# The last phase of a two-layer graph network: the residual add and half of the normalisation on another engine

### What is the reference?

```
def _layernorm(x, axis=-1, eps=1e-05):
    m = jnp.mean(x, axis=axis, keepdims=True)
    v = jnp.var(x, axis=axis, keepdims=True)
    return (x - m) / jnp.sqrt(v + eps)
...
            o_s = agg_s @ lin2_ws * a * _inv(S_MID)
            o_v = jnp.einsum('nci,cd->ndi', agg_v, lin2_wv) * a[:, :, None] * _inv(V_MID)
            pre_s = sc_s + o_s
            pre_v = sc_v + o_v
            scalars = jax.nn.silu(pre_s[:, :64])
            gates = jax.nn.sigmoid(pre_s[:, 64:96])
            gated = gates[:, :, None] * pre_v
            return jnp.concatenate([scalars, gated.reshape(n, 3 * V_OUT)], axis=-1)
...
    x = _layernorm(x + _L1_gnn_ref(x, node_vec1, src, dst, ...), axis=-1)
```

### Which lines change?

The residual add moves from VectorE to POOL. Of the normalisations, ScalarE keeps the even tiles, and POOL takes the odd ones; each counts on a semaphore of its own, and a store waits for both. There are four batches in place of six, and the four transfers of own rows are cut at tiles 1, 8 and 25 in place of 5, 15 and 30. The semaphore of the constant for the square root is folded into that of the reciprocals. A store also waits for the transfers that brought its tiles.

```diff
@@ -1110,9 +1110,9 @@
 
         O1 = V3 + S1
         RING, BANKS = 6, 8
-        BATCHES = (0, 10, 20, 30, 40, 46, NT)
+        BATCHES = (0, 16, 32, 46, NT)
         DEVIATIONS, RECIPROCALS, SHIFTS, NORMS = 5, 6, 7, 8
-        CHUNKS = (0, 5, 15, 30, NT)
+        CHUNKS = (0, 1, 8, 25, NT)
         STORES = (0, 5, 10, 15, 20, 25, 30, 35, 40, 45, 48, NT)
         self_rows = sb("self", [P, NT, O1])
         pre = [sb(f"pre{b}", [P, O1]) for b in range(RING)]
@@ -1124,9 +1124,10 @@
         ps = [ctx.enter_context(nc.psum_tensor(f"f_ps{b}", [P, 512], F32)) for b in range(BANKS)]
 
         self_in = [sem(f"self_in{c}") for c in range(len(CHUNKS) - 1)]
-        agg_mm, pre_ready, acted, gated, y_done, statted, momented, eps_made, dev_done, rs_done, shift_done, normed, stored = (
-            sem(n) for n in ("agg_mm", "pre_ready", "acted", "gated", "y_done", "statted", "momented", "eps_made",
-                             "dev_done", "rs_done", "shift_done", "normed", "stored"))
+        agg_mm, pre_ready, acted, gated, y_done, statted, momented, dev_done, rs_done, shift_done, stored = (
+            sem(n) for n in ("agg_mm", "pre_ready", "acted", "gated", "y_done", "statted", "momented",
+                             "dev_done", "rs_done", "shift_done", "stored"))
+        normed_even, normed_odd = sem("normed_even"), sem("normed_odd")
         block = ctx.enter_context(nc.Block())
 
         @block.sync
@@ -1138,7 +1139,11 @@
                 sp.dma_start(self_rows[:, a:b, :], rows("self1", a, b)).then_inc(self_in[c], 16)
             for c in range(len(STORES) - 1):
                 a, b = STORES[c], STORES[c + 1]
-                sp.wait_ge(normed, b)
+                sp.wait_ge(normed_even, (b + 1) // 2)
+                sp.wait_ge(normed_odd, b // 2)
+                for k in range(len(CHUNKS) - 1):
+                    if a <= CHUNKS[k] < b:
+                        sp.wait_ge(self_in[k], 16)
                 sp.dma_start(rows("out", a, b), self_rows[:, a:b, 0:D]).then_inc(stored, 16)
             sp.wait_ge(stored, 16 * (len(STORES) - 1))
 
@@ -1168,20 +1173,40 @@
             def normalize(n, b):
                 act.wait_ge(shift_done, b + 1)
                 nc.scalar.activation(halves(self_rows[:, n, 0:D]), features(nodes[:, n, :]), ACT.Identity, bias=shift[:, n:n + 1],
-                                     scale=rs[:, n:n + 1]).then_inc(normed, 1)
-            act.wait_ge(eps_made, 1)
+                                     scale=rs[:, n:n + 1]).then_inc(normed_even, 1)
+            act.wait_ge(rs_done, 1)
             normalized = 0
             for turn in range(NT + NORMS):
                 if turn < NT:
                     gates(turn)
                 if turn - DEVIATIONS in BATCHES[1:]:
                     deviations(BATCHES.index(turn - DEVIATIONS) - 1)
-                for _ in range(2):
-                    b = sum(end <= normalized for end in BATCHES[1:])
-                    if normalized < NT and BATCHES[b + 1] + NORMS <= turn:
-                        normalize(normalized, b)
-                        normalized += 1
-            for n in range(normalized, NT):
+                b = sum(end <= normalized for end in BATCHES[1:])
+                if normalized < NT and BATCHES[b + 1] + NORMS <= turn:
+                    normalize(normalized, b)
+                    normalized += 2
+            for n in range(normalized, NT, 2):
+                normalize(n, sum(end <= n for end in BATCHES[1:]))
+
+        @block.gpsimd
+        def _(pool):
+            def residual(n):
+                pool.wait_ge(gated, n + 1)
+                row = features(nodes[:, n, :])
+                nc.gpsimd.tensor_tensor(row, row, halves(post[n % RING][:, :]), ALU.add).then_inc(y_done, 1)
+
+            def normalize(n, b):
+                pool.wait_ge(shift_done, b + 1)
+                nc.gpsimd.tensor_scalar(halves(self_rows[:, n, 0:D]), features(nodes[:, n, :]), rs[:, n:n + 1], shift[:, n:n + 1],
+                                        ALU.mult, ALU.add).then_inc(normed_odd, 1)
+            normalized = 1
+            for turn in range(NT):
+                residual(turn)
+                b = sum(end <= normalized for end in BATCHES[1:])
+                if normalized < NT and BATCHES[b + 1] + NORMS <= turn:
+                    normalize(normalized, b)
+                    normalized += 2
+            for n in range(normalized, NT, 2):
                 normalize(n, sum(end <= n for end in BATCHES[1:]))
 
         @block.vector
@@ -1201,13 +1226,9 @@
                     in0=tanh[n % RING][:, :].unsqueeze(1).broadcast_to([P, 3, V]), scalar=1.0,
                     in1=pre[n % RING][:, 0:V3].rearrange("p (c n) -> p c n", n=V), op0=ALU.add, op1=ALU.mult).then_inc(gated, 1)
 
-            def residual(n):
-                dve.wait_ge(gated, n + 1)
-                row = features(nodes[:, n, :])
-                nc.vector.tensor_tensor(row, row, halves(post[n % RING][:, :]), ALU.add).then_inc(y_done, 1)
-
             def statistics(n):
                 dve.wait_ge(y_done, n + 1)
+                at_least(dve, momented, n - 2)
                 nc.vector.bn_stats(stats[n % 3][:, :], features(nodes[:, n, :])).then_inc(statted, 1)
 
             def moments(n):
@@ -1221,17 +1242,15 @@
 
             def shifts(b):
                 of = slice(BATCHES[b], BATCHES[b + 1])
-                dve.wait_ge(rs_done, b + 1)
+                dve.wait_ge(rs_done, b + 2)
                 nc.vector.scalar_tensor_tensor(out=shift[:, of], in0=moments_of[:, of, 0], scalar=-1.0, in1=rs[:, of],
                                                op0=ALU.mult, op1=ALU.mult).then_inc(shift_done, 1)
-            nc.vector.memset(eps[:, :], EPS).then_inc(eps_made, 1)
+            nc.vector.memset(eps[:, :], EPS).then_inc(rs_done, 1)
             for turn in range(NT + SHIFTS + 1):
                 if turn < NT:
                     before_gates(turn)
                 if 2 <= turn < NT + 2:
                     gate(turn - 2)
-                if 3 <= turn < NT + 3:
-                    residual(turn - 3)
                 if 4 <= turn < NT + 4:
                     statistics(turn - 4)
                 if 5 <= turn < NT + 5:
```

### What does the profiler show before the change?

How to read it: one execution, slowest core, us unless ns; L and a number is a source line. 1 busy time by engine, 2 the same in 40 slices (tenths; PEclk the granted TensorE clock), 3 DMA queues, 4 the chain that set the end, 5 groups by cost and what they waited for, 6 DMA issues and landing times. The chain is left out here.

```text
span 4096.9 us, 243934 instructions
## 1 busy us (share of the span) xinstructions
PE 3362.3 (82%) x91130; PEld 2559.1 (62%) x91131; DVE 2368.0 (58%) x6475; ACT 2923.1 (71%) x12105; POOL 2971.5 (73%) x3164
## 2 busy tenths in 40 slices
PE   8888888888878788777888888888878888888787
PEld 6666666666655565555766666666656666666566
DVE  6555555555544544444556666666666666666667
ACT  6666666666666666666478777777778777777776
POOL 5777777777777777777457777777777777777771
PEclk9999999999999999999999999999999999999998
DMA  5333333333333333333244444444443333333333
GB/s 158 85 85 85 87 86 85 85 85 87 75 75 75 75 75 74 75 74 74 88 121 110 107 106 110 108 109 110 107 108 99 95 96 98 96 96 98 96 95 113
DMA packets 373392, 385.54 MB, mean 94 GB/s; under 512 B 178129, under 2 KB 295029, under 8 KB 373022
## 3 DMA queue, kind: packets, MB, share of 16 engines
q0 software_dynamic: 148512, 253.66, 24.9%
q1 hardware_dynamic: 223312, 127.42, 11.8%
q10 hardware_dynamic: 1296, 1.91, 0.2%
HBM read 356.30 MB, written 23.76 MB: 93 GB/s over the span
## 5 line engine op out<-in xcount | busy, mean ns | idle before, releaser
L634 POOL DMA_INDIRECT e_rows<-scratch_table,k_index x3094 | 2924.6, 945 | 989.0 <-issue 846.0
L659 ACT ACTIVATE e_match<-e_match,e_attr 128x40 f32<-128x40 f32 x10976 | 2480.1, 316 | 143.9 <-DMA e_attr<-in_edge_attr 141.3
L695 PE MATMUL e_sum<-e_match,e_msg 128*32 128x40 f32 (+1 forms) x81536 | 1505.9, 216 | 585.2 <-DVE e_msg L900 297.3
L695 PEld LDWEIGHTS e_sum<-e_match,e_msg 128*32 128x32 f32 x81536 | 1313.4, 111 | 948.0 <-DVE e_msg L900 360.8
L892 DVE TENSOR_TENSOR e_msg<-e_w,e_rows 128x512 f32<-128x512 f32 x784 | 541.9, 691 | 1606.3 <-DMA e_rows<-scratch_table,k_index 1558.0
L652 ACT ACTIVATE e_hidden<-e_h 100x512 f32<-100x512 f32 (+1 forms) x784 | 384.0, 490 | 918.9 <-PE e_h L675 907.4
L688 PE MATMUL e_w<-k_fc,e_hidden 100*128 100x192 f32 (+1 forms) x6272 | 1026.2, 366 | 0.5 <-issue 0.5
L688 PEld LDWEIGHTS e_w<-k_fc,e_hidden 100*128 100x128 f32 (+1 forms) x6272 | 806.8, 189 | 347.2 <-issue 329.2
L675 PE MATMUL e_h<-e_inputs,k_fc 128*100 128x512 f32 (+1 forms) x1568 | 707.9, 533 | 116.3 <-issue 60.1
L895 DVE TENSOR_TENSOR e_msg<-e_w,e_rows 128x384 f32<-128x384 f32 x784 | 428.8, 547 | 0.0
L897 DVE TENSOR_TENSOR e_msg<-e_w,e_rows 128x384 f32<-128x384 f32 x784 | 428.7, 547 | 0.0
(11 more groups left out here) (131 smaller groups left out, 1017.9 us busy)
## 6 DMA issues: line engine op xcount, KB each, us to landing
e_kept_rows<-scratch_table SPq DMA_DIRECT2D x4096, 0.6 KB
e_inputs<-in_inputs SPq DMA_DIRECT2D x196, 256.0 KB
e_rows<-scratch_table,k_index POOLq DMA_INDIRECT x3094
e_attr<-in_edge_attr SPq DMA_DIRECT2D x392, 24.0 KB
e_inputs<-in_inputs SPq DMA_DIRECT2D x196, 40.0 KB
e_xb<-in_xT SPq DMA_DIRECT2D x50, 128.0 KB
scratch_yT<-m_yT SPq DMA_DIRECT2D x10, 640.0 KB, 4.4
e_xb<-scratch_yT SPq DMA_DIRECT2D x50, 128.0 KB
```

The source lines that it names most:

```text
L634: pool.indirect_dma_start(out=rows[j][:, t, :], out_offset=None, in_=table_dram, in_offset=bass.IndirectOffsetOnAxis(ap=index[k][:, c:c + ...
L659: last = nc.scalar.activation(match[j][:, t, c, :], match[j][:, t, 4, :], ACT.Copy, scale=attr[q][:, e0 + t, e:e + 1])
L695: return nc.tensor.matmul(out[32 * g:32 * g + 32, c0:c0 + n, :], m[:, f:f + 32], m5[:, which:which + n, :], start=first and opens, stop=en ...
```

### How fast was the old version?

| what | us |
|---|---|
| median of 3 executions | 4102.91 (4101.85 to 4103.57) |
| the profiled execution, its own time | 4098.87 |
| its span | 4096.9 |
| busy over the span: TensorE matmuls | 3362.3 (82%) |
| POOL | 2971.5 (73%) |
| ScalarE | 2923.1 (71%) |
| VectorE | 2368.0 (58%) |
| busy in 4050 to 4060: TensorE, VectorE, ScalarE, POOL | 10.00, 9.72, 9.01, 0.00 |
| busy in 4080 to 4090: TensorE, VectorE, ScalarE, POOL | 0.00, 7.72, 9.86, 0.00 |

### What was predicted before the run?

VectorE set the last phase's pace; without its add TensorE was to be the floor. About 7.5 us saved up to the last pre-activation and 2.4 in the tail, together about 10, gave 4093 us, range 4086 to 4102.

### What happened to the run time?

New time over old: 0.998, so close to no change.

| | us |
|---|---|
| before, median of 14 executions | 4103.24 (4100.99 to 4104.92) |
| after, median of 14 executions | 4094.14 (4092.46 to 4097.35) |
| ratio after to before, 95% interval | 0.998 (0.9971 to 0.9988) |

What follows compares the result with a forecast made beforehand.

Steps and rivals of the forecast that it cites:

- The pace: Last 68 us, VectorE: taking out the residual add's 0.23 us cuts a turn from 1.02 to 0.79 us.
- TensorE as the floor: Last phase: TensorE's tiles, 0.89 us apart from 4029.5, become the floor, with the last sum at about 4074.
- POOL keeps up: Last phase, POOL: 0.5 us an add and 0.4 us a normalisation, under 0.8 us a turn, so it keeps up.
- The milder rival: POOL's SBUF reads and VectorE's two-input gating exclude each other, eating most of 0.23 us: about 4100 us; one in four.
- The tail: Behind the last pre-activation: 12.4 us becomes about 10, with nine normalisations on each engine in parallel, saving 2.4 us.
- The first transfer: Start of the last phase: the first transfer brings about nothing, since tile 1 now waits for seven tiles.
- Fewer visits to the table: Last phase, ScalarE: gives up half its 0.42 us normalisations and two square-root table visits, and isn't the limit.

### Why was the prediction right?

The forecast was 4093 us, in a range of 4086 to 4102; the kernel took 4094.14 us. The gain was forecast as 10 us and was 9.1. Its main mechanism held. Some of its terms were wrong in size and made up for each other, and that part of the agreement is luck. The phase here is the stretch from the issue of its first transfer of own rows to the end, read from one profiled execution of each kernel; the tail is its part behind the start of the last pre-activation.

**The main cause is that the residual add no longer stands on VectorE, which set the pace of the last phase.** The changed kernel with only the add put back on VectorE took 4104.6 us against 4107.2 for the kernel before, run beside it, and so was no longer measurably faster (ratio 0.9995, 0.9985 to 1.0005). Its phase was 65.9 us against 59.0; before the change it was 67.5. That is 7.0 of the 8.55 us that the phase lost. The kernel before with nothing but the add moved to POOL had a phase of 63.2 us, 4.4 us shorter, in an execution in which TensorE began at a lower clock, and was measurably faster (ratio 0.9985, 0.9975 to 0.9994).

- *The pace.* I took the add's 0.23 us out of a turn of 1.02 us and expected 0.79. Plain turns were 0.78 to 0.79 us.
- *TensorE as the floor.* I let TensorE's 0.89 us a tile set when the last pre-activation starts. It didn't bind in the profiled execution: TensorE starts 5.5 us ahead of VectorE's second pre-activation, a lead of six tiles, and VectorE gains only 0.1 us a turn on it; TensorE's last product still started 3.0 us ahead of the last pre-activation. The last start at 47.7 us behind the first issue was as forecast (4077 less 4029.4 is 47.6), because the terms that I made too small filled the gap: two table visits at 1.5 us each, 0.8 us for the new transfers, and 0.14 us in each of 13 turns, 1.8 us, in which the gating is held up. I had put 3 us on table visits, waits on POOL and the second transfer together; these three were 5.6. That the two errors cancel to 0.1 us is luck.
- *POOL keeps up.* From a 0.29 us select of 128x128 I estimated 0.5 us for an add and 0.4 us for a normalisation, under 0.8 us a turn. They took 0.495 and 0.484 us, and back to back each follows the last after 0.46 us. The add was right, and the normalisation was 0.06 us too low, which counts nine times in the tail. "Under 0.8 us a turn" holds as an average of the phase alone: in the turns with an add and a normalisation POOL needs 0.92 us, more than a plain turn of 0.79. It can be behind for a while, as the statistics come two turns after the gating, and VectorE waited for its adds 0.5 us in all. For the add, the Trainium skill, GPSIMD Engine Reference, section 3.1 on elementwise cycle accounting, has about 2.6 cycles an element, and a dispatch for each instruction. By the cycles alone, 160 elements at 1.2 GHz make an estimate of 0.35 us; the trace, with 0.495 us, or 0.46 from one start to the next, is 0.11 to 0.15 us above it.
- *The milder rival*, that VectorE's gating and POOL's reads of SBUF exclude each other, was given one chance in four and about 4100 us. The mechanism is real, its size was small. The gating took 0.38 us in place of 0.25 where POOL had no gap between its instructions, so that the gating started while POOL's add was still running. With its tanh input moved to PSUM, so that only one input was in SBUF, it took 0.24 us beside an equally busy POOL, and the turn fell from 0.93 to 0.78 us. That fits the Trainium skill, SBUF — State Buffer, section on who interferes with whom, by which a VectorE instruction with two SBUF inputs contends with a GpSimd instruction that reads SBUF. It cost little, since in the plain turns POOL's add starts when the gating is done and ends about when the next one starts. The 13 turns in which POOL also normalises pay, and at the start the gatings of tiles 1 and 2. The phase with the tanh in PSUM ended no earlier, at 59.05 us, so what this wait is worth at the end is open: that execution began at a lower TensorE clock and had two PSUM banks fewer.
- *The tail*, which I sized at about 10 us, a saving of 2.4, is the step that failed: it was 11.3 us, a saving of 1.1. Sharing the normalisations shortened them: POOL's last ended 7.6 us behind the start of the last pre-activation, where ScalarE's had ended 10.1 us behind it. But I counted the last store at its old length. With four batches 18 tiles are normalised at the very end, and their stores stand ahead of the last one, which took 3.2 us and not 1.9. So 1.3 of the 2.4 us that were saved ahead of this store went into it. With the stores of tiles 30 to 44 left out it took 2.2 us, and the tail was 10.3 us.
- *The first transfer* was said to bring about nothing. It costs: tile 1 waited for a transfer of seven tiles and started 5.5 us behind the first issue, before the change 4.4. With the transfers cut at tiles 5, 15 and 30 again the phase was 0.8 us shorter; the medians can't tell the two apart.
- *Fewer visits to the table.* ScalarE isn't the limit of plain turns, but each visit takes it away for 2.9 us (two table loads of 1.28 us and a square root), and at the faster pace VectorE covers less of that: a visit cost the turns 0.8 us before the change (1.55 + 1.07 + 1.22 - 3 x 1.02) and 1.5 us after it. So two visits cost as much as the four did. With six batches the changed kernel's phase was 60.8 us, 1.8 us more. Of this, 0.6 us had come up ahead of the first visit, in an execution in which TensorE began at a lower clock; about 1.2 us is left for the batches.

### What carries over to other kernels?

When one engine sets the pace in a short phase, moving one of its instructions to an idle engine pays even if it takes twice as long there (here 0.495 us for 0.23), as long as the idle engine's instruction falls between those of the other engine that read two inputs from SBUF. Check the sum for what the faster pace exposes (a table visit that was half hidden) and for what is bunched at the end: fewer batches leave more work, and more stores, for the tail. Cut the first transfer small only if the second one is there in time.

### What did the runs show of the hardware that was not expected?

- POOL's instructions of 128x160 in float32 follow each other every 0.46 us, whether an add of two tensors or one tensor with a factor and a shift per partition; the second input cost nothing that could be seen (495 and 484 ns in the records).
- VectorE's gating with both inputs in SBUF was held up for 0.14 us beside a gapless POOL; its pre-activation, with one of its two large inputs in PSUM, was not: it took 0.38 us both beside a busy POOL and in turns without POOL's normalisations.
- TensorE's granted clock in the first 4 us of the phase was 1.00 (2.4 GHz) in four executions and 0.50, 0.50, 0.52 and 0.57 in the other four, that is at 1.2 GHz for all of it or most. In all eight TensorE had done much the same before: idle for 3.8 to 4.4 us, 3.1 to 3.4 us of products for the last sums, idle for 1.4 us. They differ in when the clock fell to 0.50. In the four that began the phase at 1.00 it fell between 0.7 us ahead of the start of these products and 0.4 us behind it, and was back at 1.00 before the phase began. In the other four it fell 1.2 to 2.0 us ahead of the products and was back only 3.4 to 4.3 us into the phase. At the lower level the first tiles were 1.65 to 1.84 us apart and not 0.89, which took away two tiles of TensorE's lead. Rows of the table of stretches (busy us and count of PE, PEld, DVE, ACT, POOL, then PEclk, DMA share, GB/s) show the clock where the products start, for the kernel before and for the one with six batches:

```profile
4024.00:4025.00 1.00, 0.22 (x15) 0.22 (x19) 0.95 (x3) 0.00 (x0) 0.00 (x0) 1.00 0.00 0
```

```profile
4027.00:4028.00 1.00, 0.07 (x4) 0.07 (x8) 1.00 (x3) 0.00 (x0) 0.00 (x0) 0.50 0.00 0
```

  The row of the first 4 us of the phase, for the changed kernel:

```profile
4035.95:4039.95 4.00, 3.99 (x36) 4.00 (x37) 0.48 (x2) 0.38 (x2) 0.00 (x0) 1.00 0.65 184
```

  and for the one with six batches, with half the multiplications in the same time:

```profile
4032.70:4036.70 4.00, 3.97 (x18) 4.00 (x19) 0.48 (x2) 0.38 (x2) 0.00 (x0) 0.50 0.71 187
```

- The point at which an execution reached the last phase differed by up to 10 us (4029.4 to 4039.5 us) between profiled executions, with the same work ahead of it. A change worth under 10 us of 4100 is read from the phase, not from two spans.
